# Another layout for the nodes, their scores and the padding in the preparation of a three-layer graph-attention kernel

## What was changed

- Node p * 25 + k now stands in partition p. A DMA of `x` or of `feats[0]` covers five k, so a run is 2,560 or 2,640 bytes in place of 512 or 528. `x` lands in a buffer of its own, `XI`, and is asked for first on ScalarE's queue; ScalarE copies it later into `X` (`X_copied`), whose rows have 132 floats.
- ScalarE writes `xT` with a step of 25 floats, so that its columns stay in the order of the nodes. The source scores read `xT` with that step, in five parts (`x_scores0` to `x_scores4`), each with its VectorE copy and its store. The scores of the destinations (`node_scores`) are matmuls of their own, 7 and 18, at two later places.
- The offsets are spread behind the second turned group in place of the fourth, and `heads_spread` stands ahead of `columns`.
- The padding is 128 rows of 19 integers, stored ahead of the copy of `src`.
- The weights of layers two and three are loaded behind the stores of `mask_d`.

```
-TRAIL = PADDED - LEAD - E
+TRAIL = 19 * P
...
-    X = rbuf[2][0:NODES, 0:BLKS * 132].rearrange("p (b c) -> p b c", c=132)
+    X = rbuf[2][0:NODES, 0:BLKS * 132].rearrange("p (k c) -> p k c", c=132)
+    XI = mem[0:NODES, windows0:windows0 + BLKS * P].rearrange("p (k c) -> p k c", c=P)
...
+        sp.wait_ge(sem("pads_made"), 3)
+        sp.dma_start(dst_p[LEAD + E:PADALL].rearrange("(p e) -> p e", p=P), padD).then_inc(sem("dst_padded"), 16)
+        sp.dma_start(dst_p[0:LEAD].unsqueeze(0), lead).then_inc(sem("dst_padded"), 16)
         sp.dma_start(src_p[LEAD:LEAD + E].rearrange("(p e) -> p e", e=425), src.rearrange("(p e) -> p e", e=425)).then_inc(sem("src_padded"), 16)
-        sp.wait_ge(sem("pads_made"), 3)
-        sp.dma_start(dst_p[LEAD + E:PADDED].unsqueeze(0), padD).then_inc(sem("dst_padded"), 16)
-        sp.dma_start(dst_p[0:LEAD].unsqueeze(0), lead).then_inc(sem("dst_padded"), 16)
-        sp.dma_start(src_p[LEAD + E:PADDED].unsqueeze(0), padS).then_inc(sem("src_padded"), 16)
+        sp.dma_start(src_p[LEAD + E:PADALL].rearrange("(p e) -> p e", p=P), padS).then_inc(sem("src_padded"), 16)
+        for c in range(NCH):
+            sp.wait_ge(sem("X_copied"), c + 1)
+            sp.wait_ge(sem("dve_made"), dve_count(f"x_scored{c}"))
+            sp.dma_start(feats[0].rearrange("(p k) c -> p k c", k=BLKS)[:, c * CB:(c + 1) * CB, :],
+                         X[:, c * CB:(c + 1) * CB, :]).then_inc(sem("feats0_out"), 16)
...
+        for c in range(NCH):
+            act.dma_start(XI[:, c * CB:(c + 1) * CB, :], x.rearrange("(p k) c -> p k c", k=BLKS)[:, c * CB:(c + 1) * CB, :]).then_inc(sem("x_in"), 16)
         act.dma_start(Wt[0], w["W"].rearrange("(d p) c -> p d c", p=P)).then_inc(sem("score_weights0"), 16)
...
-        for c in range(NCH):
-            act.dma_start(X[:, c * CB:(c + 1) * CB, 0:P],
-                          x[c * 625:(c + 1) * 625, :].rearrange("(b p) c -> p b c", p=NODES)).then_inc(sem("x_in"), 16)
...
-            nc.scalar.activation(xT[:, 0, 4 * k * NODES:(4 * k + n) * NODES], ps[5 + k % 2][:, 0:n * NODES], ACT.Copy).then_inc(sem("xT_made"), 1)
+            nc.scalar.activation(xT[:, 0, :].rearrange("f (p k) -> f k p", k=BLKS)[:, 4 * k:4 * k + n, :],
+                                 ps[5 + k % 2][:, 0:n * NODES].rearrange("f (k p) -> f k p", p=NODES), ACT.Copy).then_inc(sem("xT_made"), 1)
+        for c in range(NCH):
+            nc.scalar.activation(X[:, c * CB:(c + 1) * CB, 0:P], XI[:, c * CB:(c + 1) * CB, :], ACT.Copy).then_inc(sem("X_copied"), 1)
...
-        for b in range(BLKS):
-            last = nc.tensor.matmul(ps[7][0:NODES, 8 * b:8 * b + 8], lhsT=xT[:, 0, b * NODES:(b + 1) * NODES], rhs=vv[0][:, 0, :], start=True, stop=True)
-        last.then_inc(sem("pe_prep"), 1)
+        columns = xT[:, 0, :].rearrange("f (p k) -> f k p", k=BLKS)
+        for k in range(BLKS):
+            last = nc.tensor.matmul(ps[XBANK[k // CB]][0:NODES, 4 * k:4 * k + 4], lhsT=columns[:, k, :], rhs=vv[0][:, 0, 0:4], start=True, stop=True)
+            if k % CB == CB - 1:
+                last.then_inc(sem("pe_prep"), 1)
+
+        def node_scores(first, end):
+            for b in range(first, end):
+                last = nc.tensor.matmul(ps[7][0:NODES, 128 + 4 * b:132 + 4 * b], lhsT=xT[:, 0, b * NODES:(b + 1) * NODES], rhs=vv[0][:, 0, 4:8], start=True, stop=True)
+            return last
```

More of the change, by code:

```diff
@@ L46 @@
 PADDED = 435 * P
-TRAIL = PADDED - LEAD - E
+TRAIL = 19 * P
+PADALL = LEAD + E + TRAIL
 SUMW = 148
@@ L50 @@
 ZW = 128
+XBANK = (7, 0, 6, 5, 2)
 LEADW = ZW - 4 * PW
@@ L1408, in fast_path @@
     bmul = sumb[1][0:GR, 1280:1730]
-    PE_STEPS = ("columns", "heads_spread", "x_turned0", "x_turned1", "x_turned2", "x_turned3", "offsets_spread", "x_turned4", "x_turned5", "x_turned6", "x_scores", "src_turned", "pair_firsts", "base_row", "locals_turned", "bases_spread", "flags_summed", "factors_turned")
-    DVE_STEPS = ("rows_cast", "heads_cast", "tile_found", "starts_found", "offsets_made", "x_vectors", "x_scored", "src_cast", "indices_made", "firsts", "bases_made", "local_rows", "flags_made", "base_row_kept", "path_known", "mask_rows", "factor_rows", "tables_made")
+    PE_STEPS = ("heads_spread", "columns", "x_turned0", "x_turned1", "offsets_spread", "x_turned2", "x_turned3", "x_turned4", "x_turned5", "x_turned6",
+                "x_scores0", "x_scores1", "x_scores2", "x_scores3", "x_scores4", "src_turned", "pair_firsts", "base_row", "locals_turned", "bases_spread", "flags_summed", "node_scores", "factors_turned")
+    DVE_STEPS = ("rows_cast", "heads_cast", "tile_found", "starts_found", "offsets_made", "x_vectors",
+                 "x_scored0", "x_scored1", "x_scored2", "x_scored3", "x_scored4", "src_cast", "indices_made", "firsts", "bases_made", "local_rows", "flags_made", "base_row_kept", "path_known", "mask_rows", "factor_rows", "tables_made")
     def pe_count(name):
@@ L1718, in prepare_pe @@
     def prepare_pe(pe):
-        pe.wait_ge(sem("dve_made"), dve_count("rows_cast"))
+        pe.wait_ge(sem("dve_made"), dve_count("heads_cast"))
+        nc.tensor.matmul(ps[0][0:BLKS + 1, 0:416], lhsT=ones[0:1, 0:BLKS + 1], rhs=headF, start=True, stop=True).then_inc(sem("pe_prep"), 1)
         for k in range(7):
@@ L1731, in turn_x @@
             for j in range(n):
-                last = nc.tensor.transpose(ps[5 + k % 2][:, j * NODES:(j + 1) * NODES], X[:, 4 * k + j, 0:P], ident[0:NODES, 0:NODES])
+                last = nc.tensor.transpose(ps[5 + k % 2][:, j * NODES:(j + 1) * NODES], XI[:, 4 * k + j, :], ident[0:NODES, 0:NODES])
             last.then_inc(sem("pe_prep"), 1)
-        for k in range(4):
+        for k in range(2):
             turn_x(k)
@@ L1740, in prepare_pe @@
         nc.tensor.matmul(ps[1][0:BLKS, 8:9], lhsT=dF, rhs=startP[0:BLKS + 1, :], start=True, stop=True).then_inc(sem("pe_prep"), 1)
-        for k in range(4, 7):
+        for k in range(2, 7):
             turn_x(k)
@@ L1751, in prepare_pe @@
         last.then_inc(sem("pe_prep"), 1)
+        node_scores(0, 7)
         pe.wait_ge(sem("dve_made"), dve_count("firsts"))
@@ L1765, in prepare_pe @@
         nc.tensor.matmul(ps[6][0:1, 0:2], lhsT=ones[:, 0:1], rhs=flags, start=True, stop=True).then_inc(sem("pe_prep"), 1)
+        node_scores(7, BLKS).then_inc(sem("pe_prep"), 1)
         pe.wait_ge(sem("dve_made"), dve_count("factor_rows"))
@@ L1991, in prepare_dve @@
         score_vectors(v, DENSE[0]).then_inc(sem("dve_made"), 1)
[L1992 to L1995, removed]
+        for c in range(NCH):
+            v.wait_ge(sem("pe_prep"), pe_count(f"x_scores{c}"))
+            v.tensor_copy(X[:, c * CB:(c + 1) * CB, P:P + 4], ps[XBANK[c]][0:NODES, 4 * c * CB:4 * (c + 1) * CB].rearrange("p (k c) -> p k c", c=4)).then_inc(sem("dve_made"), 1)
         v.wait_ge(sem("src_rows"), 16 * NCH)
@@ L2038, in prepare_dve @@
         link(v, v.tensor_scalar(basew, basew, colw[0:GR, :], None, ALU.add))
+        v.wait_ge(sem("pe_prep"), pe_count("node_scores"))
+        v.tensor_copy(dnode[0][:, :, 0:4], ps[7][0:NODES, 128:128 + 4 * BLKS].rearrange("p (b c) -> p b c", c=4))
         v.wait_ge(sem("pe_prep"), pe_count("factors_turned"))
```

24 lines of the change are left out of this document (10 added, 14 removed).

## The program it belongs to

```
h = (x @ W).reshape(n, heads, c)
e = (h * a_src).sum(-1)[src] + (h * a_dst).sum(-1)[dst]
e = where(e > 0, e, 0.2 * e)
w = exp(e - segment_max(e, dst)[dst])
alpha = w / segment_sum(w, dst)[dst]
out = segment_sum(h[src] * alpha, dst)        # concat, or mean over heads
x = elu(out + b + x @ sW + sb)
```

## Baseline

| what | value |
|---|---|
| median of 3 runs | 1950.58 us (1949.48 to 1951.79) |
| the profiled execution | 1949.09 us, its span 1947.1 us |
| mean granted TensorE clock | 0.764 |
| GpSimd busy | 1365.8 us of the span |
| TensorE busy | 1340.1 us |
| VectorE busy | 858.8 us |
| ScalarE busy | 351.2 us |

### One profiled run, no edit

One profiled execution on the slowest core, in us unless ns is written; L12 is line 12 of the kernel. 1 busy time (PEld: TensorE's weight loads), 2 busy tenths in 40 slices (PEclk: granted clock), 3 DMA queues, 4 the chain that ended last, 5 costly groups with the idle time before them and its releaser, 6 DMA issues.

```text
span 1947.1 us, 26120 instructions
## 1 busy us (share of the span) xinstructions
PE 1340.1 (69%) x8636; PEld 1281.3 (66%) x8636; DVE 858.8 (44%) x2616; ACT 351.2 (18%) x1059; POOL 1365.8 (70%) x1379
## 2 busy tenths in 40 slices
PE   4257777777777736777777777763777777777776
PEld 3147677767676736677777777763777777776776
DVE  2534444444443413344434443432555555555554
ACT  1001111111111101111111111110222222222223
POOL 2477777777777367777777777717777777777771
PEclk9985555555555658888888888885888888888888
DMA  3422222233232234444444444414444444444441
GB/s 102 111 59 69 69 69 70 70 75 72 70 70 69 50 99 112 119 118 118 118 119 118 118 120 122 122 50 113 119 119 118 120 118 120 120 119 119 119 116 26
DMA packets 118549, 191.08 MB, mean 98 GB/s; under 512 B 25057, under 2 KB 81732, under 8 KB 118394
## 3 DMA queue, kind: packets, MB, share of 16 engines
q0 software_dynamic: 58032, 151.42, 30.3%
q1 hardware_dynamic: 56791, 35.91, 6.4%
q10 hardware_dynamic: 3582, 1.99, 0.4%
HBM read 178.80 MB, written 10.86 MB: 97 GB/s over the span
## 4 chain that ended last, share of the span: by engine, by line
POOL 50%; issue 17%; PE 17%; DMA 6%; DVE 5%; DVEq 1%; ACTq 1%; ACT 1%; SPq 1%; POOLq 0%
POOL mem L1574 50%; PE ps L1831 9%; DMA mem<-feats,mem 5%; PE ps L1849 2%; DVEq L2193 1%; PE ps L1819 1%; ACTq L1634 1%; DVE mem L2088 1%; DMA feats<-mem 1%; PE ps L1796 1%; PE ps L1788 1%; SPq L1486 1%; PE ps L1746 1%; PE ps L1853 1%; DMA mem<-in_x 0%
## 5 line engine op out<-in xcount | busy, mean ns | idle before, releaser
L1574 POOL DMA_INDIRECT mem<-feats,mem x1350 | 1349.8, 1000 | 504.7 <-issue 397.9
L1831 PE MATMUL ps<-mem 128*128 128x128 f32 x4500 | 809.6, 340 | 4.2 <-DVE mem L2115 4.2
L1831 PEld LDWEIGHTS ps<-mem 128*128 128x128 f32 x4500 | 737.1, 248 | 10.3 <-DVE mem L2115 3.5
L1661 ACT ACTIVATE mem<-ps 128x240 f32 (+5 forms) x675 | 207.2, 307 | 1054.6 <-PE ps L1831 1036.9
L1796 PE MATMUL ps<-mem 128*72 128x48 f32 (+1 forms) x150 | 36.5, 340 | 445.0 <-DVE mem L2059 445.0
L1796 PEld LDWEIGHTS ps<-mem 128*72 128x72 f32 (+1 forms) x150 | 24.8, 222 | 461.5 <-DVE mem L2059 461.5
L2088 DVE TENSOR_TENSOR mem<-mem 128x504 f32<-128x504 f32 (+1 forms) x225 | 165.5, 766 | 2.7 <-DVE mem L2078 0.2
L1849 PE MATMUL ps<-mem 128*125 128x64 f32 (+1 forms) x1200 | 159.6, 292 | 2.5 <-ACT mem L1661 2.5
L2056 DVE TENSOR_TENSOR mem<-mem,ps 128x72 f32<-128x72 f32 (+1 forms) x75 | 18.2, 243 | 320.0 <-DMA mem<-feats,mem 320.0
L1849 PEld LDWEIGHTS ps<-mem 128*125 128x125 f32 x1200 | 157.1, 210 | 3.0 <-ACT mem L1661 3.0
L2115 DVE TENSOR_TENSOR mem<-mem,ps 128x4 f32 (+2 forms) x600 | 98.6, 164 | 107.8 <-ACT mem L1661 104.9
(11 more groups left out here) (159 smaller groups left out, 1178.8 us busy)
## 6 DMA issues: line engine op xcount, KB each, us to landing
mem<-feats,mem POOLq DMA_INDIRECT x1350
mem<-dloc_d SPq DMA_DIRECT2D x225, 63.0 KB
feats<-mem SPq DMA_DIRECT2D x25, 127.9 KB
feats<-mem SPq DMA_DIRECT2D x25, 127.0 KB
mem<-mask_d SPq DMA_DIRECT2D x50, 63.3 KB
mem<-mask_d SPq DMA_DIRECT2D x25, 94.9 KB
feats<-mem SPq DMA_DIRECT2D x5, 322.3 KB
mem<-in_x ACTq DMA_DIRECT2D x5, 312.5 KB
```

What stands on the lines that cost most here:

```text
L1574: pool.indirect_dma_start(out=rows[:, t, :], out_offset=None, in_=feats[l.number], in_offset=bass.IndirectOffsetOnAxis(ap=idx[:, i * TB + ...
L1661: nc.scalar.activation(o.rearrange("p (d h) w -> p d h w", h=l.H), i_, ACT.Copy).then_inc(lsem("evacuated"), 1)
L1831: last = nc.tensor.matmul(z[:, d * ZW:(d + 1) * ZW], lhsT=rows[:, 2 * p + k, d * P:(d + 1) * P], rhs=wide_weights(l, B, 2 * p + k), start= ...
```

## Forecast, written ahead of the run

GpSimd's gather pace was taken to bound the layers, so the start counts: first gather 27.9 us earlier, 2 back for slower gathers, 1949.1 - 26 = 1923, plus 1.5 for the median of runs: 1924, range 1911 to 1936.

## Timing with the edit

The edit saved 1.0% of the run time.

The changed kernel takes **1927.22 us** in the median of four runs (1926.21 to 1933.05), the kernel before 1950.03 (1947.61 to 1951.79, four runs). The ratio of the runs is 0.990, with a 95% interval of 0.9885 to 0.9915: faster by 1%, clear of noise. (The two medians differ by 22.8 us, 1.2%.) The forecast was 1924, in a range of 1911 to 1936. The profiled execution took 1926.21 us with a span of 1924.4 us, so the spans differ by 22.7.

A forecast was written before the change was run, and what follows sets the result against it.

The forecast's parts named there:

- Only the start counts: Layers: GpSimd sets their pace, so moving the first gather's start moves the end by as much, unless something becomes late.
- Five engines: Transfers of x and the table: DMAs of 125 partitions use five engines, before and after the change.
- Rival 4: Transfers: a rate of packets bounds them, not five engines; first gather near 39 us, 1915 us in all; 12%.
- `x` lands at 19.5: Load of x: landed at 19.5 us in place of 32.4, 12.9 earlier.
- The time per packet between two sizes: Transfers: 0.038 ns a byte more, so 107 ns for a load packet and 117 ns for a store packet.
- The heads and the starts: Preparation: small transfers share engines with x; heads land at 12 to 13 us, starts found at 21.
- Turning and `x_scores`: TensorE's preparation: offsets and turning keep 8.3 us, x_scores start at 27.8 and end at 38.4, ScalarE's strided writes hidden.
- Rival 1: x_scores: the 100-byte step costs, 16.6 us if weight loads pay 1.56 times; 1927 to 1930 us in all; 15%.
- The table: Stores of the table: first issued at 30.1 us, 1.5 to first packets, 14 of stream, through at 45.7.
- First gather: End of the preparation: GpSimd's first gather at 47.5 us, 27.9 earlier.
- What comes back: Early layers: gathers slowed beside VectorE's late preparation cost 2 us; the tables' delay costs nothing.
- rival 5: Layers: TensorE's clock stays low, some 90 us a layer, 2013 us and more in all; 2%.

The follow-up runs named there:

- e1_split: The changed kernel with each load of x and each store of the table cut into two DMAs, of 112 and 13 partitions: 1912.85 us.
- e7_before_split: The kernel before with only its loads of x and stores of the table cut into DMAs of 112 and 13 partitions: 1926.90 us.
- e9_one_store_wait: The changed kernel with all five stores of the table waiting for the last part of the scores: 1932.27 us.
- e8_before_order: The kernel before with x asked for first on ScalarE's queue and the later layers' weights loaded behind mask_d: 1940.59 us.
- e6_short_loads: The changed kernel with x loaded straight into X in runs of 512 bytes, without ScalarE's five copies: 1930.98 us.
- e3_weights_early: The changed kernel with the weights of layers two and three back at their old place, behind the padding: 1931.33 us.
- e5_split_ordered: e1_split with x_scores reading an ordered copy in the free half of xT, which ScalarE puts in node order later: 1908.23 us.
- e2_flat: The changed kernel with xT written and read in order, without the 25-float step; some scores take other nodes' columns: 1926.19 us.
- e4_heads_first: The changed kernel with ScalarE's queue waiting for the heads before it asks for x: 1931.91 us.

## Looking back

### Why the prediction was right

- **Only the start counts.** Right: the rest of the span moved by 1.1 us in the profiled pair, and by at most 4 in any run.
- **Five engines.** Right in what it forecast, and borne out by e1_split and e7_before_split: the share rose from 30.4% to 82% for `x`, and from 36% to 95% for the table. By the rule of the Trainium skill, "DMA: Bandwidth & Descriptors", section "Why a DMA increments its semaphore by 16 and not by 1", the number of engines is the largest up to 16 that divides the slowest dimension, so a DMA of 112 partitions gets 16 and one of 13 gets 13. The trace agrees, with these shares. Rival 4 of the prediction (a rate of packets) is refuted.
- **`x` lands at 19.5.** TensorE turned to it at 19.76 without a wait for it, so it had landed; its packets run from 1.67 to 19.28 in the trace. In e9_one_store_wait, which is the same up to there, TensorE got it at 20.46. The time per packet between two sizes was a fair price: 110 ns measured for 107, and 121 for 117 in the stores. Of the 12.7 us between the two places where TensorE turns to `x`, the order gave 8.7 (e8_before_order) and the longer runs 3 to 4 (e6_short_loads, against e9 and the changed kernel).
- **The heads and the starts.** Mis-sized: 15.18 us for 12 to 13, and 22.6 for 21. The mechanism, small packets behind large ones, was right; what the sum missed is that SP's own issue was held too (2.96 us for one element at line 1478). Where it wasn't, the heads were near the forecast: 11.48 in e9_one_store_wait and 12.26 in e3_weights_early, with 0.56 and 0.57 us for that issue. The starts came 1.5 us late, and `x_scores` with them.
- **Turning and `x_scores`.** This is the step that was taken too lightly: the strided writes were to be "hidden under these if they keep near their present pace", and nothing was set down for them or for the strided reads. The copies of a group took 1106 ns, not 588, and TensorE waited for them: from the offsets' end to `x_scores` it is 5.87 us (24.45 to 30.32), against 4.71 in e5_split_ordered. `x_scores` took 11.80, not 10.65. Rival 1 was right in kind, with 11% for the weight loads in place of 56%, and 88% for ScalarE's writes, which cost 1.2 us on the way where the rival took 2., from which it took the 56%, don't isolate the step: the reduce of 1481 ns writes 128 sums and the one of 952 ns six. Together they held `x_scores` back to 30.32 (27.8 forecast) and the last part to 42.3 (38.7). The rule of the Trainium skill on lines of 16 bytes ("SBUF — State Buffer", section "Door 1: The DMA port swizzle") speaks of a penalty for each access that crosses to a new line. The trace agrees, with 88% in one place and 11% in the other.
- **The table.** 14 us of stream and 2.5 around it were forecast; from the first store at 33.10 to the landing at 50.88 it took 17.8. The stream itself was the term that was too small: its packets run from 33.84 to 50.35, 16.5 us. The 1.5 us to first packets, for which the prediction names no row, were 0.7. The stream is the bound: e9 shows it from one side (a later start costs 8.1), e2_flat from the other (the 3.3 us that `x_scores` were shorter give nothing).
- **First gather.** 51.65 for 47.5: 3.0 us up to the first store (1.5 of the starts, 1.2 of ScalarE's writes, the rest mostly of the longer first part) and 1.2 behind it (2.5 more of stream, 1.3 less around it).
- **What comes back.** 2 us were set down for slower gathers; the first 54 took as long as before, so this term was nothing. The first layer as a whole took 615.6 us from its first gather to the second layer's, for 611.8, and the layers behind it made up for most of that; from kernel to kernel it lies between 611.8 and 616.1. VectorE's wide work meets the gathers of block 1 now, where it met block 0's. The tables' delay cost nothing, as forecast: VectorE scored block 0 at 87.78, as the score vectors ended (87.86) and not when its rows landed. That 87.9 had been forecast is luck: VectorE began the layers 2.0 us late (67.55 for 65.6), and waited 4.8 us for `dloc_d` on the way, not 6.9.
- So the two errors were of opposite sign, 4.2 us too early and 2 too dear, and that the forecast is off by 3.2 us only owes 2 us to it. The remaining 1.1 us are less than the spread of the rest; the gathers took 1.0 us more in all (1350.8 for 1349.8). The sum written out is 1949.1 - 27.9 + 2 + 1.5 = 1924.7, where 1924 stands. Rival 1's 1927 to 1930 holds the measured 1927.22 too, but not by its way, a last store that comes late: e2_flat shows that the end of `x_scores` held nothing. What the step cost up to the first store is an estimated 1.4 us, 1.2 in the writes and a fifth of the 1.17 in `x_scores`.

The granted clock after gives rival 5 no ground: 0.59 in the first layer and 0.86 in the second, where the earlier trace rows have 0.55 and 0.86.

```profile
500.00:600.00 100.00, 73.08 (x361) 68.63 (x359) 42.16 (x136) 14.76 (x62) 76.54 (x78) 0.59 0.29 69
1000.00:1200.00 200.00, 148.92 (x1113) 144.45 (x1113) 80.78 (x264) 33.06 (x120) 153.51 (x153) 0.86 0.45 120
```

What stays open: why the gathers of one kernel take up to 6.6 us more than those of another (1346.7 to 1353.3), though each is the same work. That is where most of the spread of the rest lies; no run looked for its cause.

### What to carry to other kernels

Look at a transfer's share of the engines while it is alone: near 5/16, as here for 125 partitions, it wasn't the bytes, nor the packets, but how the DMA was cut, and a cut into 112 and 13 gave as much as a new layout with all its copies, strides and new waits. Before an edit makes runs longer or reorders queues, try the one that brings the idle engines in; both together, with an ordered `xT`, gave 1908.23 us (e5_split_ordered), 2.2% below the kernel before. And where the kernel's pace is set elsewhere, as by GpSimd here, compare starts in the profile: a run's time carried 3 us of its own to either side, while the start, read once for each kernel, told differences of one or two.

### What the runs showed of the hardware

- **Small transfers behind large ones.** The heads, 415 elements of 4 bytes and one more, landed at 15.18 us beside five DMAs of `x` with 2,560-byte packets, at 7.68 with 512-byte packets (e6_short_loads), at 5.70 when `x` was cut into 112 and 13 partitions (e1_split), and at 4.37 with no `x` beside them (e4_heads_first). In e9_one_store_wait, with the same program up to there as the changed kernel, they landed at 11.48: this one is not stable, and goes with SP's second issue, of 0.56 us there and 2.96 in the changed kernel.
- **A step of 100 bytes** cost ScalarE's writes 88% and TensorE's weight loads 11% (236 against 213 ns a pass).
- **The records of the clock.** e2_flat shows the pace of `x_scores` change in the middle, with the granted clock beside it:

```profile
29.00:30.20 1.20, 1.20 (x12) 1.20 (x12) 0.00 (x0) 1.20 (x3) 0.90 (x2) 1.00 0.16 38
30.20:31.40 1.20, 1.20 (x13) 1.20 (x13) 0.23 (x2) 1.20 (x3) 0.90 (x2) 0.97 0.29 68
31.40:33.40 2.00, 2.00 (x12) 2.00 (x11) 0.21 (x2) 0.57 (x1) 1.70 (x2) 0.50 0.36 79
```

12 to 13 passes in 1.2 us at a grant near 1.00, then 12 in 2.0 us at 0.50. In the kernel before, all 50 went at the slow pace with a grant of 1.00 in the record, here six microseconds of them:

```profile
41.00:47.00 6.00, 6.00 (x30) 6.00 (x30) 0.00 (x0) 0.00 (x0) 4.55 (x5) 1.00 0.19 45
```

A record of 1.00 early in this program is thus no proof of the upper level (2.4 GHz); what a matmul took is. TensorE's pace in the preparation differs between runs for that reason, by 1.2 us up to `x_scores` in e7_before_split, and by 2.2 us within them in e2_flat (8.48 against 10.63 in order).
